# Softmax of grouped attention in two halves by query: four heads with 32 queries each, both score units side by side

### What is the reference?

```python
Q = (layernorm(x) @ Wq.T).reshape(b, s, 8, 4, 128)
K = (ctx @ Wk.T).reshape(b, s, 8, 128)
V = (ctx @ Wv.T).reshape(b, s, 8, 128)
scores = einsum('bqhed,bkhd->bheqk', Q, K) * 128 ** -0.5
scores = where(causal, scores, finfo.min)        # s = 64, lower triangle
probs = softmax(scores)
attn = einsum('bheqk,bkhd->bqhed', probs, V).reshape(b, s, 4096)
x = x + tanh(g_xattn) * (attn @ Wd.T)
x = x + tanh(g_ffn) * (layernorm(x) @ dequantized_w.T + bias)
```

### What was edited?

The two parts of the softmax are cut by query and no longer by head. Part 0 holds all four heads with queries 0 to 31 (128 partitions), part 1 all four heads with queries 32 to 63. Since the mask is causal, queries 0 to 31 see keys 0 to 31 only, so part 0 works on 32 keys for each sequence: its score matmuls have 32 moving columns, and its operations on VectorE and ScalarE have 256 elements for each partition in place of 512. Keys 32 to 63 of its probabilities are zeroed once, at the start; the transposes and the products with V keep their sizes. The scores of part 0 go to the bank `pp`, those of part 1 to `ps`, and the two score units stand next to each other, ahead of q unit 0. The order of VectorE's and ScalarE's instructions stays. In the last step, too, the second score unit moves ahead of y unit 0 of the step before.

```diff
@@ -21,7 +21,8 @@
 BPB = BT // S
-PAIRS = HPG // 2
+HALVES = 2
+HQ = S // HALVES
 STEPS = BLOCKS * GROUPS
@@ -77,12 +78,12 @@
         wd = sb("wd", [P, 2, HPG, D], F16)
-        q = sb("q", [P, 2, BPB, HPG, S], F16)
+        q = sb("q", [P, 2, BPB, HALVES, HPG, HQ], F16)
         k = sb("k", [P, 2, BT], F16)
...
         v_dup = sb("v_dup", [P, 2, BPB, 2, DK], F16)
-        sc = sb("sc", [P, PAIRS, BPB, S])
-        pr = sb("pr", [P, PAIRS, BPB, 2, S], F16)
+        sc = sb("sc", [P, HALVES, BPB, S])
+        pr = sb("pr", [P, HALVES, BPB, 2, S], F16)
         pT = sb("pT", [P, BPB, HPG, S], F16)
@@ -203,6 +204,11 @@
 
+        def keys(u):
+
+            return HQ * (u + 1)
+
+
         def scale_count(s, col):
@@ -420,14 +426,15 @@
             pool.memset(mask[:, :, :], 0.0).then_inc(const_0, 1)
-            pool.wait_ge(const_0, 3)
+            pool.memset(pr[:, 0, :, :, HQ:S], 0.0).then_inc(const_0, 1)
+            pool.wait_ge(const_0, 4)
             pool.affine_select(out=ident[:, :], in_=ident[:, :], compare_op=ALU.not_equal, fill=1.0, base=0,
                                pattern=[[-1, P]], channel_multiplier=1).then_inc(const_ok, 1)
-            for half in range(2):
-                pool.wait_ge(const_ok, half + 1)
-                rows = mask[half * S:(half + 1) * S, 0, :]
+            for h in range(HPG):
+                pool.wait_ge(const_ok, h + 1)
+                rows = mask[h * HQ:(h + 1) * HQ, 0, HQ:S]
                 pool.affine_select(out=rows, in_=rows, compare_op=ALU.is_ge, fill=MASKED, base=0,
-                                   pattern=[[-1, S]], channel_multiplier=1).then_inc(const_ok, 1)
+                                   pattern=[[-1, HQ]], channel_multiplier=1).then_inc(const_ok, 1)
 
@@ -618,7 +625,8 @@
                 act.wait_ge(q_mm, 4 * m + h + 1)
-                act.activation(q[:, HI, :, h, :], pa[h % 2][:, :].rearrange("p (b s) -> p b s", b=BPB), ACT.Copy,
+                act.activation(q[:, HI, :, :, h, :],
+                               pa[h % 2][:, :].rearrange("p (b u s) -> p b u s", b=BPB, u=HALVES), ACT.Copy,
                                scale=Q_SCALE).then_inc(q_hi, 1)
@@ -648,16 +656,16 @@
                 act.wait_ge(shifted, 2 * n + p + 1)
-                act.activation(sc[:, p, :, :], sc[:, p, :, :], ACT.Exp).then_inc(exp_ok, 1)
+                act.activation(sc[:, p, :, 0:keys(p)], sc[:, p, :, 0:keys(p)], ACT.Exp).then_inc(exp_ok, 1)
 
...
                 act.wait_ge(norm_ok, 2 * n + p + 1)
-                act.copy(pr[:, p, :, HI, :], sc[:, p, :, :]).then_inc(p_hi, 1)
+                act.copy(pr[:, p, :, HI, 0:keys(p)], sc[:, p, :, 0:keys(p)]).then_inc(p_hi, 1)
 
...
                 act.wait_ge(pT_mm, 2 * n + p + 1)
-                act.copy(pT[:, :, 2 * p:2 * p + 2, :],
-                         pp[:, :].bitcast(F16).rearrange("p (b e s) -> p b e s", b=BPB, e=2)).then_inc(pT_ok, 1)
+                act.copy(pT[:, :, :, p * HQ:(p + 1) * HQ],
+                         pp[:, :].bitcast(F16).rearrange("p (b h s) -> p b h s", b=BPB, h=HPG)).then_inc(pT_ok, 1)
 
@@ -847,8 +855,8 @@
                 dve.wait_ge(q_hi, 4 * m + h + 1)
-                lo_part(q[:, LO, :, h, :], pa[h % 2][:, :].rearrange("p (b s) -> p b s", b=BPB), Q_SCALE,
-                        q[:, HI, :, h, :], q_lo)
+                lo_part(q[:, LO, :, :, h, :], pa[h % 2][:, :].rearrange("p (b u s) -> p b u s", b=BPB, u=HALVES), Q_SCALE,
+                        q[:, HI, :, :, h, :], q_lo)
 
@@ -862,30 +870,30 @@
                 dve.wait_ge(s_mm, 2 * n + p + 1)
-                dve.scalar_tensor_tensor(out=sc[:, p, :, :], in0=ps[:, :].rearrange("p (b s) -> p b s", b=BPB),
-                                         scalar=f_score[:, n:n + 1], in1=mask[:, :, :].to_broadcast([P, BPB, S]),
+                dve.scalar_tensor_tensor(out=sc[:, p, :, 0:keys(p)], in0=(pp, ps)[p][:, 0:BPB * keys(p)].rearrange("p (b s) -> p b s", b=BPB),
+                                         scalar=f_score[:, n:n + 1], in1=mask[:, :, S - keys(p):S].to_broadcast([P, BPB, keys(p)]),
                                          op0=ALU.mult, op1=ALU.add).then_inc(s_masked, 1)
                 dve.wait_ge(s_masked, 2 * n + p + 1)
-                dve.tensor_reduce(row_max[:, p, :], sc[:, p, :, :], AX.X, ALU.max).then_inc(max_ok, 1)
+                dve.tensor_reduce(row_max[:, p, :], sc[:, p, :, 0:keys(p)], AX.X, ALU.max).then_inc(max_ok, 1)
                 dve.wait_ge(max_ok, 2 * n + p + 1)
-                dve.tensor_tensor(sc[:, p, :, :], sc[:, p, :, :],
-                                  row_max[:, p, :].unsqueeze(2).to_broadcast([P, BPB, S]),
+                dve.tensor_tensor(sc[:, p, :, 0:keys(p)], sc[:, p, :, 0:keys(p)],
+                                  row_max[:, p, :].unsqueeze(2).to_broadcast([P, BPB, keys(p)]),
                                   ALU.subtract).then_inc(shifted, 1)
...
                 dve.wait_ge(exp_ok, 2 * n + p + 1)
-                dve.tensor_reduce(row_sum[:, p, :], sc[:, p, :, :], AX.X, ALU.add).then_inc(sum_ok, 1)
+                dve.tensor_reduce(row_sum[:, p, :], sc[:, p, :, 0:keys(p)], AX.X, ALU.add).then_inc(sum_ok, 1)
                 dve.wait_ge(sum_ok, 2 * n + p + 1)
...
                 dve.wait_ge(inv_ok, 2 * n + p + 1)
-                dve.scalar_tensor_tensor(out=sc[:, p, :, :], in0=sc[:, p, :, :], scalar=P_SCALE,
-                                         in1=row_inv[:, p, :].unsqueeze(2).to_broadcast([P, BPB, S]),
+                dve.scalar_tensor_tensor(out=sc[:, p, :, 0:keys(p)], in0=sc[:, p, :, 0:keys(p)], scalar=P_SCALE,
+                                         in1=row_inv[:, p, :].unsqueeze(2).to_broadcast([P, BPB, keys(p)]),
                                          op0=ALU.mult, op1=ALU.mult).then_inc(norm_ok, 1)
...
                 dve.wait_ge(p_hi, 2 * n + p + 1)
-                dve.tensor_tensor(pr[:, p, :, LO, :], sc[:, p, :, :], pr[:, p, :, HI, :],
+                dve.tensor_tensor(pr[:, p, :, LO, 0:keys(p)], sc[:, p, :, 0:keys(p)], pr[:, p, :, HI, 0:keys(p)],
                                   ALU.subtract).then_inc(p_lo, 1)
@@ -1265,17 +1273,23 @@
 
-                pe.wait_ge(q_hi, 4 * n + 2 * p + 2)
-                pe.wait_ge(q_lo, 4 * n + 2 * p + 2)
                 if p == 0:
+                    pe.wait_ge(q_hi, 4 * n + 4)
+                    pe.wait_ge(q_lo, 4 * n + 4)
                     pe.wait_ge(k_hi, n + 1)
                     pe.wait_ge(k_lo, n + 1)
-                wait(pe, s_masked, 2 * n + p)
+                    wait(pe, pT_ok, 2 * n)
+                    if n < GROUPS:
+                        pe.wait_ge(w_exp_ok, scale_count(n + 1, 3))
+                    if n % GROUPS == 4 and n // GROUPS + 1 < BLOCKS:
+                        pe.wait_ge(c_exp_ok, n // GROUPS + 2)
+                else:
+                    wait(pe, s_masked, 2 * n)
                 for b in range(BPB):
                     for a, c in PASSES:
-                        last = pe.matmul(ps[:, b * S:(b + 1) * S],
-                                         q[:, a, b, 2 * p:2 * p + 2, :].rearrange("p e s -> p (e s)"),
-                                         k[:, c, b * S:(b + 1) * S],
+                        last = pe.matmul((pp, ps)[p][:, b * keys(p):(b + 1) * keys(p)],
+                                         q[:, a, b, p, :, :].rearrange("p h s -> p (h s)"),
+                                         k[:, c, b * S:b * S + keys(p)],
                                          start=((a, c) == PASSES[0]), stop=((a, c) == PASSES[-1]))
@@ -1283,10 +1297,8 @@
                 wait(pe, pT_ok, 2 * n + p)
-                if p == 0 and n < GROUPS:
-                    pe.wait_ge(w_exp_ok, scale_count(n + 1, 3))
-                if p == 0 and n % GROUPS == 4 and n // GROUPS + 1 < BLOCKS:
-                    pe.wait_ge(c_exp_ok, n // GROUPS + 2)
+                if p == 0:
+                    pe.wait_ge(s_masked, 2 * n + 1)
                 bank16 = pp[:, :].bitcast(F16)
@@ -1432,8 +1444,8 @@
                 score_unit(n, 0)
+                score_unit(n, 1)
                 q_unit(m, 0)
-                score_unit(n, 1)
                 q_unit(m, 1)
```

More of the change, by code:

```diff
@@ L105, in build @@
         primed = sb("primed", [P, 1])
-        row_max = sb("row_max", [P, PAIRS, BPB])
-        row_sum = sb("row_sum", [P, PAIRS, BPB])
-        row_inv = sb("row_inv", [P, PAIRS, BPB])
+        row_max = sb("row_max", [P, HALVES, BPB])
+        row_sum = sb("row_sum", [P, HALVES, BPB])
+        row_inv = sb("row_inv", [P, HALVES, BPB])
         gates = sb("gates", [P, 2])
@@ L501, in ffn_add @@
                 pool.tensor_tensor(acc(t), acc(t), part, ALU.add).then_inc(out_pool, 1)
-            pool.wait_ge(const_ok, 3)
+            pool.wait_ge(const_ok, 1 + HPG)
             ln_lo(0)
@@ L1074, in _ @@
             weight_scale(1, slice(1, 4))
-            dve.wait_ge(const_ok, 3)
+            dve.wait_ge(const_ok, 1 + HPG)
             for n in range(LAST):
```

### What does the profiler show before the change?

One profiled execution on the slowest core, in us unless ns is written; L12 is line 12 of the kernel. 1 busy time (PEld: TensorE's weight loads), 2 busy tenths in 40 slices (PEclk: granted clock), 3 DMA queues, 4 the chain that ended last, 5 costly groups with the idle time before them and its releaser, 6 DMA issues.

```text
span 1078.0 us, 20146 instructions
## 1 busy us (share of the span) xinstructions
PE 1032.4 (96%) x8000; PEld 581.3 (54%) x8000; DVE 718.7 (67%) x1361; ACT 488.4 (45%) x937; POOL 240.0 (22%) x242
## 2 busy tenths in 40 slices
PE   4899999999999999999999999999999999999995
PEld 2455554555555555555555555555555555555542
DVE  5856677677578666665567576656667655556688
ACT  5767584685624334343435333254433433333322
POOL 1545664466604000110002210110000400000013
PEclk9999999999999999999999999999999999999997
DMA  7648545433363242333222443313323332233211
GB/s 272 206 155 285 203 149 179 158 115 140 106 206 132 94 147 102 115 118 118 90 65 102 177 157 118 98 44 114 118 98 118 118 117 81 69 107 137 69 31 58
DMA packets 64250, 137.08 MB, mean 127 GB/s; under 512 B 5408, under 2 KB 38176, under 8 KB 53536
## 3 DMA queue, kind: packets, MB, share of 16 engines
q1 hardware_dynamic: 64160, 135.81, 36.8%
HBM read 93.85 MB, written 25.17 MB: 110 GB/s over the span
## 4 chain that ended last, share of the span: by engine, by line
PE 80%; DVE 8%; ACT 5%; issue 2%; POOL 0%; DVEq 0%; ACTq 0%; POOLq 0%
PE pa L1202 36%; PE py L1202 30%; PE av L1309 5%; PE ps L1276 3%; PE pp L1292 2%; PE py L1370 2%; PE av L1346 1%; DVE sc L865 1%; ACT junk L560 1%; DVE row_max L869 1%; DVE sc L871 1%; ACT junk L570 1%; DVE sc L882 1%; DVE q L825 1%; ACT wd L616 1%
## 5 line engine op out<-in xcount | busy, mean ns | idle before, releaser
L1202 PE MATMUL pa<-xT,wq 128*128 128x512 f16 x1536 | 347.1, 380 | 7.3 <-DVE q L825 4.6
L1202 PE MATMUL py<-wd,att 128*128 128x512 f16 x1488 | 338.9, 380 | 0.1
L1202 PEld LDWEIGHTS pa<-xT,wq 128*128 128x128 f16 x1536 | 144.2, 98 | 179.5 <-issue 20.1
L1202 PEld LDWEIGHTS py<-wd,att 128*128 128x128 f16 x1488 | 144.0, 98 | 157.4 <-issue 2.6
L904 DVE SCALAR_TENSOR_TENSOR xacc<-py,f_y,xacc 128x512 f32<-128x512 f32 x128 | 95.9, 749 | 137.8 <-PE py L1202 137.7
L621 ACT ACTIVATE q<-pa 128x512 f16<-128x512 f32 x128 | 75.8, 592 | 235.3 <-PE pa L1202 235.2
L666 ACT ACTIVATE att<-av 128x256 f16<-128x256 f32 x256 | 80.8, 385 | 154.1 <-PE av L1309 153.6
L895 DVE SCALAR_TENSOR_TENSOR att<-av,att 128x256 f16<-128x256 f32 x256 | 93.4, 417 | 66.0 <-ACT att L666 66.0
L825 DVE SCALAR_TENSOR_TENSOR q<-pa,q 128x512 f16<-128x512 f32 x128 | 87.5, 684 | 22.6 <-ACT q L621 22.6
L1202 PE MATMUL pa<-wv,cT 128*128 128x128 f16 x1536 | 96.2, 219 | 0.0
L1202 PEld LDWEIGHTS pa<-wv,cT 128*128 128x128 f16 x1536 | 89.8, 98 | 0.9
(11 more groups left out here) (123 smaller groups left out, 1089.4 us busy)
## 6 DMA issues: line engine op xcount, KB each, us to landing
wq<-kept_q SPq DMA_DIRECT2D x24, 1024.0 KB, 7.0
wd<-kept_d SPq DMA_DIRECT2D x23, 1024.0 KB, 4.8
v_dup<-v_nat SPq DMA_DIRECT2D x128, 128.0 KB, 2.4
raw_d<-in_wdT SPq DMA_DIRECT2D x8, 1024.0 KB, 8.9
kept_q<-wq SPq DMA_DIRECT2D x8, 1024.0 KB, 8.7
kept_d<-wd SPq DMA_DIRECT2D x8, 1024.0 KB, 4.8
raw_q<-in_wqT SPq DMA_DIRECT2D x7, 1024.0 KB, 5.3
wk<-kept_k SPq DMA_DIRECT2D x24, 256.0 KB, 7.3
```

The source lines that it names most:

```text
L1202: last = pe.matmul(out, stationary(a, i), moving(b, i), start=(i == 0 and (a, b) == PASSES[0]), stop=(i == count - 1 and (a, b) == PASSES[ ...
```

### How long did it take before?

| | before |
|---|---|
| median of three runs (lowest, highest) | 1077.08 us (1075.03 to 1078.61) |
| profiled execution: own time, span | 1079.74 us, 1078.0 us |
| PE busy, share of the span | 1032.4 us, 96% |
| PEld busy | 581.3 us, 54% |
| DVE busy | 718.7 us, 67% |
| ACT busy | 488.4 us, 45% |
| POOL busy | 240.0 us, 22% |
| mean granted TensorE clock | 0.991 |
| DVE passes over the softmax parts, mean of one | 678 to 769 ns, 64 of each kind |

### What did the forecast say?

The prediction took TensorE to bound the kernel and summed 1077.1 - 1 (score matmuls) + 5 (new waits) - 3 (old waits given back) = 1078 us, no measurable change, range 1068 to 1083 us.

### Faster or slower?

Change in run time: -0.29%.

| | before | after |
|---|---|---|
| median of 13 runs each (lowest, highest) | 1077.08 us (1074.93 to 1080.18) | 1074.54 us (1072.30 to 1078.34) |
| ratio after / before, 95% interval | | 0.9971 (0.9962 to 0.9981) |
| profiled execution: own time, span | 1079.74, 1078.0 us | 1073.39, 1071.6 us |
| mean granted TensorE clock | 0.991 | 0.994 |

The change makes the kernel 0.29% faster, 2.0 to 4.1 us. The two profiled executions lie 6.4 us apart, more than the medians.

A forecast was written before the change was run, and what follows sets the result against it.

The forecast's parts named there:

- narrower score matmuls: TensorE's score unit of half 0: each matmul keeps its own weight load, 29 ns a pair, so only 1 us gained in all.
- new waits: Fourth q unit: VectorE's chain starts 0.70 us later, shorter normalise returns 0.5; 0.2 us in some 28 steps, +5 us.
- old waits given back: TensorE's waits for pT (5.2 us) and q's low part (5.1 us): shorter exp, casts and score passes return about 3 us.
- TensorE bounds the kernel: Whole kernel: TensorE busy 1032.4 of 1078.0 us; VectorE and ScalarE savings count only where they end a TensorE wait.
- a price that follows the columns: Score matmuls: 32 columns cost half, gaining 11 us less 2 us of net waits, 1068 us; no chance of its own.
- if no wait is given back: TensorE's old waits for pT and q's low part all stay: slower, at 1082 us; no chance of its own.

### Why was the prediction wrong?

The prediction was 1078 us with no measurable change, as a gain of 1 us from narrower score matmuls, 5 us of new waits and 3 us of old waits given back. The time, 1074.54 us, lies in its range of 1068 to 1083 us, but the kernel became faster by 0.29% (0.19 to 0.38%). All three terms were too small, the gains by more than the cost, and that the sum came within 4 us is luck: the errors partly cancel.

The main cause: two large effects nearly cancel. Half-wide work for one part of the softmax makes the kernel 12.8 us faster when the order of the kernel before is kept (ratio 0.9881). This was measured with the cut by head, on a kernel that leaves out half of the keys of two heads, since the cut by query does not allow the old order. The new order, with both score units ahead of the q units, takes 9.8 us of it back: 0.9971 / 0.9881 = 1.0091. What is left comes from the first block, the eight steps in which ScalarE and VectorE also prepare the weights. Its first step became 2.0 us shorter, clock apart, as a wait for q's low part fell from 2.15 to 0.25 us, and the next five some 0.3 us each (32.49 us before, 32.15 after, in a typical one). A steady step became 0.07 us longer (30.20 and 30.27 us). With the order alone, at full width, the kernel took 1094.21 us, 1.53% or 16.5 us slower; with narrow passes the order costs less, because the shorter passes of half 0 (the part with half of the keys) shorten the late chain: its normalise takes 1.02 us in place of 1.56.

- **That TensorE bounds the kernel, and that vector time counts only where a wait ends: right.** VectorE's busy time fell by 47.8 us and the time by 2.5.
- **That 24 matmuls of 32 columns cost as much as those of 64, since each has its own weight load, a gain of 1 us: wrong.** The narrow unit takes 0.61 us where the wide one takes 0.70: 25.4 ns a pair against 29. That is 0.10 us in each of 32 steps, some 3 us. With the matmuls alone put back at 64 columns the kernel had no gain left (1078.22 us, ratio 1.0007 (0.9994 to 1.0020)). The other end that the prediction named, a price that follows the columns (11 us), is wrong too. The Trainium skill, page "TensorE: Matmul & The Clock Gate", section "Back-to-back issue gap", puts matmuls of 1 to 64 columns at an issue floor of about 25 ns. The trace agrees at 32 columns with 25.4 ns and differs at 64, where it has 29 ns; that is what the section's formula for the gap of a single matmul, N / 2.4 + 2.5 ns, gives for N = 64.
- **That the fourth q unit would wait 0.2 us more in some 28 steps, 5 us: right in kind and in the steady steps, too small in the first block.** A steady step takes 30.27 us with the change and 30.05 us with the narrow half in the old order; the 23 steps behind the first block cost 713.6 and 709.1 us. The eight steps of the first block cost 261.5 and 257.2 us. Together that is 8.8 us where 5 were forecast (its own 28 steps of 0.2 us make 5.6). The prediction carried the wait of a steady step over to the first block. The next views are the second step, TensorE and ScalarE, with the change, and then with the narrow half in the old order:

```profile
73.63 0.76 PE L1290 MATMUL pp<-k,q 128*128 128x32 f16 x24
...
82.47 0.41 ACT L663 CAST pr<-sc 128x256 f16<-128x256 f32 x1 [1.57 <-DVE sc L890]
...
83.18 2.75 PE L1210 MATMUL pa<-xT,wq 128*128 128x512 f16 x12 [0.32 <-DVE q L833]
...
90.85 1.00 ACT L667 COPY pT<-pp 128x1024 f16<-128x1024 f16 x1
...
91.91 1.05 PE L1321 MATMUL av<-pT,v_dup 128*128 128x256 f16 x8 [0.73 <-ACT pT L667]
```

```profile
72.46 0.76 PE L1281 MATMUL ps<-k,q 128*128 128x32 f16 x24
...
76.35 7.93 PE L1207 MATMUL pa<-xT,wq 128*128 128x512 f16 x36
...
80.61 0.41 ACT L660 CAST pr<-sc 128x256 f16<-128x256 f32 x1 [0.87 <-DVE sc L887]
...
89.00 1.00 ACT L664 COPY pT<-pp 128x1024 f16<-128x1024 f16 x1
...
90.06 1.05 PE L1314 MATMUL av<-pT,v_dup 128*128 128x256 f16 x8 [0.73 <-ACT pT L664]
```

With the change the fourth q unit starts 83.18 - 73.63 = 9.55 us after the step's first score matmul and the products with V start 18.28 us after it. In the old order the 36 matmuls of q units 1 to 3 run through at 216 ns each, so the fourth unit starts at 76.35 + 24 x 0.216 = 81.53, or 9.07 us into the step, and the products with V at 17.60 us. So the fourth q unit is 0.48 us late and the products with V 0.68 us. Their delay does not come through the q unit but through ScalarE. Its cast of half 0's probabilities, which waits for VectorE's normalise, starts 82.47 - 73.63 = 8.84 us into the step with the change and 80.61 - 72.46 = 8.15 us in the old order. From there ScalarE, which also squares and splits the coming weights in this block, works without a pause until the second copy of pT ends, 9.38 us later with the change and 9.39 in the old order. The products with V wait for that copy, 0.73 us in both kernels, so the 0.69 us by which VectorE's chain is late arrive whole. Five of the eight steps are like this one; of the other three the first is 0.7 us shorter with the change, the seventh 1.6 us longer and the eighth the same. In a steady step nothing waits there.
- **That about 3 us of the old waits are given back: wrong in size, and the most mis-sized term.** With only the vector and scalar passes of half 0 narrow, in the old order, the kernel took 1067.47 us: 10.9 us less. The estimate was a part of the 5.1 and 5.2 us that the list of waits showed for q's low part and for pT. The wait for q's low part did fall, to 1.7 us, but that for pT ahead of the products with V did not fall (5.4 us). What the estimate left out: the waits of the transposes for pT (1.5 us in the list, gone in that run), the pause ahead of the fourth q unit in each steady step, which is in no line of the list, some 0.05 us (30.20 us against 30.15), and most of all the first block, whose steps fell from 32.49 to 31.55 us while the listed wait ahead of their fourth q unit was 0.35 us. There the same row of ScalarE sets the pace: its cast starts 8.25 us into the step in place of 8.97, and the row behind the cast is shorter too, so that the products with V start at 17.68 us in place of 18.62. TensorE comes to them earlier as well, and still waits 0.73 us: the list shows no change where the step became 0.94 us shorter. With the change as it is the cast starts at 8.84 us and the products at 18.28, which is the 0.34 us that remain of this gain.
- **That the kernel would take 1082 us if no wait is given back: a slip.** The terms, 1077.1 - 1 + 5, add up to 1081.1 us. It does not bear on the rest.

The order need not cost anything. With the change as it is, but with VectorE doing the second scores while it waits for q unit 0, the kernel took 1062.41 us (ratio 0.9854): the q units run through and a steady step takes 30.06 us. That run also shows where the loss lay: not in TensorE's order, but in a VectorE chain that kept its order while its second scores had to wait behind the first q unit, which came 0.70 us later than in the old order.

### What carries over to other kernels?

When a change moves work earlier on the bounding engine, look at what that does to the consumers' program order: here a late input stood ahead of work that was ready, and reordering the consumer was worth 12 us. A match without slack in the trace (an input ready 0.1 us before its use) passes on each delay in full, and the list of waits doesn't show such a match, so time one whole step from its first matmul to the next one's. A listed wait that keeps its length doesn't mean that nothing was gained, since both sides of it can come earlier. Size each stage by its own slack: the block in which ScalarE was behind paid 0.68 us in each of five steps, the steady one 0.22.

### What did the runs show of the hardware?

The granted clock explains 3.4 of the 6.4 us between the two profiled executions. Two stretches of the kernel before (us, busy of PE, PEld, DVE, ACT and POOL, granted clock, DMA share, GB/s):

```profile
50.00:56.50 6.50, 4.37 (x14) 1.68 (x15) 5.66 (x9) 4.40 (x8) 6.33 (x5) 0.74 0.90 333
...
164.00:170.00 6.00, 5.57 (x22) 2.62 (x23) 1.83 (x10) 0.23 (x1) 0.00 (x0) 0.72 0.79 252
```

The granted clock is 0.74 and 0.72 of the full one: for part of both stretches it is at its lower level (1.2 GHz). After the change the same work runs at 1.00, from 50 to 56.5 us and from 160 to 166. The first drop comes with the end of a 2.15 us wait for q's low part, shown here on TensorE of the kernel before:

```profile
52.13 4.44 PE L1202 MATMUL pa<-xT,wq 128*128 128x512 f16 x12 [2.15 <-DVE q L825]
```

This unit of 12 matmuls takes 4.44 us; after the change, at the full clock, the same unit takes 2.75, so the drop costs 1.7 us. The second drop follows a 1.18 us wait, and after the change the same wait of 1.18 us has no drop behind it. Of the five executions traced in the experiments two had no such drop ahead of the end, one had one and two had two. So the drops come and go between executions. The wait for q's low part in the first step was over 2 us in two of the seven traces, before the change (2.15 us) and with the new order at full width (2.14 us), and both have a drop there; in the other five it was at most 1.0 us and none has. No run varied this wait alone, so that it makes the drop likelier is not shown.

VectorE's narrow pass took 0.75 us in one step and 0.42 us in the next. Both are in the timeline after the change:

```profile
628.37 1.27 POOL L508 TENSOR_TENSOR xacc<-xacc,xn 128x512 f32<-128x512 f32 x1 [1.32 <-DVE xacc L1026]
628.72 0.42 DVE L877 TENSOR_REDUCE row_max<-sc 128x8 f32<-128x256 f32 x1
629.17 0.75 DVE L879 TENSOR_TENSOR sc<-sc,row_max 128x256 f32<-128x256 f32 x1
```

```profile
658.78 0.42 DVE L879 TENSOR_TENSOR sc<-sc,row_max 128x256 f32<-128x256 f32 x1
```

GpSimd's operation with two tensors runs to 629.64; VectorE's pass starts at 629.17 and ends 0.28 us after GpSimd's. Ten more narrow passes with two inputs in this trace took longer than usual under a GpSimd operation, and each ends 0.28 to 0.29 us after the GpSimd operation with two tensors. The reduction at 628.72, under the same GpSimd operation, keeps its 0.42 us. The Trainium skill, page "SBUF — State Buffer", section "Who interferes with whom", says that a VectorE operation with two inputs in SBUF contends with a GpSimd operation that reads SBUF, through the read port that they share, and that a reduction never does. The trace agrees with both.
